# Attention: the negated row maxima reach the query tile by DMA through memory instead of TensorE and VectorE

**Profiler page.** How to read it: one execution, slowest core, us unless ns; L and a number is a source line. 1 busy time by engine, 2 the same in 40 slices (tenths; PEclk the granted TensorE clock), 3 DMA queues, 4 the chain that set the end, 5 groups by cost and what they waited for, 6 DMA issues and landing times. The chain is left out here.

```text
span 5690.8 us, 85460 instructions
## 1 busy us (share of the span) xinstructions
PE 4587.3 (81%) x21250; PEld 2143.5 (38%) x21250; DVE 4838.8 (85%) x8291; ACT 3680.8 (65%) x8896; POOL 1277.9 (22%) x1594
## 2 busy tenths in 40 slices
PE   5777777776878899989899898989989992369996
PEld 2322333223565333323333333333333320258885
DVE  5888888886655699999999999999999996677777
ACT  4555555553243499989899998999989991123331
POOL 2555454553300111111111111111111113200100
PEclk8888888889989799999999999999999996589998
DMA  1000000000001301101011101011010101000000
GB/s 54 1 0 1 0 0 0 0 0 32 23 6 34 78 1 14 14 13 14 4 14 14 15 12 15 3 15 14 12 15 3 14 3 34 0 17 11 14 8 30
DMA packets 113929, 78.84 MB, mean 14 GB/s; under 512 B 73059, under 2 KB 109414, under 8 KB 109942
## 3 DMA queue, kind: packets, MB, share of 16 engines
q1 hardware_dynamic: 112774, 73.81, 6.6%
q10 hardware_dynamic: 720, 0.05, 0.0%
HBM read 52.86 MB, written 20.97 MB: 13 GB/s over the span
## 5 line engine op out<-in xcount | busy, mean ns | idle before, releaser
L1449 DVE TENSOR_REDUCE a_neg_c<-a_S 128x1 f32<-128x512 f32 x4096 | 2492.3, 681 | 62.1 <-PE a_S L1499 55.0
L1423 ACT ACTIVATE a_S<-a_S,a_neg_c 128x512 f32<-128x512 f32 (+3 forms) x2304 | 1525.8, 667 | 100.5 <-DVE a_neg_c L1449 97.3
L1499 PE MATMUL a_S<-a_k,a_q 96*128 96x512 bf16 x4096 | 1291.0, 394 | 242.3 <-ACT a_S L1423 160.2
L1433 ACT ACTIVATE a_prob<-a_B 128x512 f32<-128x512 f32 (+3 forms) x2304 | 1322.0, 601 | 155.3 <-PE a_B L1513 153.9
L1513 PE MATMUL a_B<-a_q,a_k 99*128 99x512 bf16 (+3 forms) x2304 | 795.1, 367 | 63.3 <-ACT a_prob L1433 42.2
L1499 PEld LDWEIGHTS a_S<-a_k,a_q 96*128 96x128 bf16 x4096 | 344.9, 99 | 1115.9 <-ACT a_S L1423 880.3
L217 POOL TENSOR_TENSOR m_h<-m_h,m_crep 128x1024 f32<-128x1024 f32 x256 | 611.5, 2389 | 603.0 <-ACT m_h_end L320 600.4
L520 PE MATMUL m_Y<-m_h,ident 128*128 128x512 f32 x1024 | 587.3, 703 | 134.4 <-POOL m_h L217 98.5
L410 DVE TENSOR_TENSOR_SCAN m_h<-m_dA,m_h_end,m_dBx 128x512 f32<-128x512 f32 x512 | 627.7, 1268 | 15.1 <-ACT m_dA L306 4.6
L1385 POOL TENSOR_TENSOR a_prob<-a_prob,a_keep 128x128 f32<-128x128 f32 x512 | 228.4, 456 | 1724.6 <-ACT a_prob L1433 1720.3
L1423 ACT ACTIVATION_READ_ACCUMULATOR a_S<-a_S,a_neg_c 128x1 f32 x2304 | 567.3, 246 | 0.0
(11 more groups left out here) (305 smaller groups left out, 6376.8 us busy)
## 6 DMA issues: line engine op xcount, KB each, us to landing
parts<-p_parts SPq DMA_DIRECT2D x48, 256.0 KB, 2.5
a_q<-parts SPq DMA_DIRECT2D x96, 128.0 KB, 6.4
a_k<-parts SPq DMA_DIRECT2D x96, 128.0 KB, 7.1
X<-in_L_attn_x SPq DMA_DIRECT2D x4, 1024.0 KB, 17.2
tail_x<-in_x_tiles SPq DMA_DIRECT2D x8, 512.0 KB, 4.0
z<-a_z SPq DMA_DIRECT2D x16, 256.0 KB, 4.5
o_z<-z SPq DMA_DIRECT2D x8, 512.0 KB, 3.9
out<-X SPq DMA_DIRECT2D x8, 512.0 KB, 3.0
```

Of the source, the lines that this page charges most:

```text
L1423: nc.scalar.activation(ps, ps, ACT.Exp, bias=neg_c[:, b, i, c:c + 1], accum_out=sums_c[:, b, i, c:c + 1]).then_inc(low_summed, 1)
L1433: nc.scalar.activation(prob[:, x % RING, 0:w], ring_bank("block", x)[:, 0:w], ACT.Exp).then_inc(prob_ready, 1)
L1449: nc.vector.tensor_reduce(neg_c[:, b, i, c:c + 1], S[S_BANK[x]][:], AX.X, ALU.max, negate=True).then_inc(unit_max, 1)
L1499: nc.tensor.matmul(S[S_BANK[x]][:], q[0:QK_ROWS, b, i * P:(i + 1) * P], k[0:QK_ROWS, b, c * KC:(c + 1) * KC], start=True, stop=True).then_ ...
```

**Starting point.**

| | us |
|---|---|
| median of 3 runs | 5695.57 (5686.56 to 5702.28) |
| the profiled execution's own time | 5692.58 |
| its span in the profile | 5690.8 |
| PE busy | 4587.3 (81%) |
| DVE busy | 4838.8 (85%) |
| ACT busy | 3680.8 (65%) |
| POOL busy | 1277.9 (22%) |
| row copies (DVE, x128), first to last start | 1979.0 to 4710.7 |

**Reference program.**

```python
def _L1_attn_ref(embedded, Wq, bq, Wk, bk, Wv, bv, gamma, beta):
    H = 16
    q = embedded @ Wq.T + bq          # k, v alike; split into heads of 16
    ...
    qk = jnp.einsum('bhqd,bhkd->bhqk', q, k) / jnp.float32(np.sqrt(s))
    p = jax.nn.softmax(qk, axis=-1)
    p = p * jnp.triu(jnp.ones((s, s), dtype=p.dtype), k=0)
    z = jnp.einsum('bhqk,bhkd->bhqd', p, v)
    ...
    return layernorm(embedded + z) * gamma + beta
```

**Patch.** The three terms are written by GpSimd into a tile with two buffers. SyncE sends them to a small tensor in memory, transposing on the way (128 partitions by 3 by 4 elements of two bytes), waits until they have landed, and sends them from there into the three rows of q (3 rows of 512 elements). The TensorE transposes, the VectorE copies, the bf16 identity and the PSUM bank that a row took in the block ring are gone. SyncE gets an order of its own in `head_order`, in which the row DMAs, the loads and the z store stand; the other engines' orders are computed anew by it. The start value of the semaphore `low_summed` is 512 instead of 1.

```diff
+LOW_FREE = 512
...
-    kinds = {"pe": ("row", "turn", "unit", "block", "value"), "act": ("low", "exp", "weight"),
-             "dve": ("negate", "rowcopy", "zcopy", "zraw", "max", "total"),
-             "pool": ("split", "mask", "lift", "part", "zout", "vnext")}
-    latency = {"pe": 270, "act": 180, "dve": 150, "pool": 150}
-    length = {"unit": 222, "max": 598, "negate": 110, "split": 2500, "row": 260, "rowcopy": 600, "zcopy": 600,
+    kinds = {"pe": ("turn", "unit", "block", "value"), "act": ("low", "exp", "weight"),
+             "dve": ("negate", "zcopy", "zraw", "max", "total"),
+             "pool": ("split", "mask", "lift", "part", "zout", "vnext"),
+             "sp": ("rowdma", "load", "store")}
+    latency = {"pe": 270, "act": 180, "dve": 150, "pool": 150, "sp": 0}
+    length = {"unit": 222, "max": 598, "negate": 110, "split": 2500, "rowdma": 5000, "load": 1200, "store": 100, "zcopy": 600,
...
-        if kind in ("row", "block"):
-            own = at("split", h, x) if kind == "row" else at("rowcopy", h, BLOCKS[x][0])
-            return [own, at(*ring[-NB]) if len(ring) >= NB else 0]
-        if kind == "rowcopy":
-            return [at("row", h, x)]
+        if kind == "block":
+            return [at("rowdma", h, BLOCKS[x][0]), at(*ring[-NB]) if len(ring) >= NB else 0]
+        if kind == "rowdma":
+            return [at("split", h, x)]
...
-        neg3 = sb("neg3", [P, TPC, ROWS], BF16)
+        neg3 = sb("neg3", [P, 2, SPLIT, TPC], BF16)
...
+                def run(kind, h, b, x, p):
+                    if kind == "rowdma":
+                        n = h * NCH + TURN[x]
+                        done = (n + 1) * ROW
+                        sp.wait_ge(neg_split, done)
+                        sp.wait_ge(row_ready, done)
+                        sp.dma_start(rows_dram[b].rearrange("s t p -> p s t"), neg3[:, TURN[x] % 2],
+                                     allow_slow_non_contiguous=True).then_inc(row_kept, 16)
+                        sp.wait_ge(row_kept, done)
+                        sp.dma_start(q[QK_ROWS:, b, x * CH:(x + 1) * CH],
+                                     rows_dram[b].rearrange("s t p -> s (t p)")).then_inc(row_ready, 16)
+                    elif kind == "load":
+                        if not isinstance(h, int) or 0 < h < H - 1:
+                            rows = bass.ds(h * HD + HD, HD)
+                            sp.wait_ge(valued, FREE + h * NQ)
+                            load(1 - b, rows)
+                    elif kind == "store":
+                        head = bass.ds(h, 1)
+                        sp.wait_ge(z_out, FREE + h + 1)
+                        sp.dma_start(z_dram[head].rearrange("o (i p) d -> p (o i) d", p=P),
+                                     z[:, b]).then_inc(z_stored[b], 16)
...
-                        pool.wait_ge(neg_T, FREE + n)
-                        top, mid, low = (neg3[:, :, QK_ROWS + s] for s in range(SPLIT))
+                        if not isinstance(n, int) or n > 1:
+                            pool.wait_ge(row_kept, (n - 1) * ROW)
+                        top, mid, low = (neg3[:, TURN[x] % 2, s] for s in range(SPLIT))
...
-                    elif kind == "rowcopy":
-                        dve.wait_ge(neg_T, FREE + h * NCH + TURN[x] + 1)
-                        nc.vector.tensor_copy(q[QK_ROWS:, b, x * CH:(x + 1) * CH],
-                                              ring_bank("row", x)[QK_ROWS:ROWS, :]).then_inc(row_ready, 1)
...
-                    elif kind == "row":
-                        pe.wait_ge(neg_split, h * NCH + TURN[x] + 1)
-                        wait_ring(pe, kind, h, p, x)
-                        for t in range(TPC):
-                            last = nc.tensor.matmul(ring_bank(kind, x)[0:ROWS, t * P:(t + 1) * P], neg3[:, t, :],
-                                                    identb[:], start=True, stop=True)
-                        last.then_inc(neg_T, 1)
                     elif kind == "block":
                         g, kb, r = BLOCKS[x]
                         w = block_width(x)
-                        pe.wait_ge(row_ready, FREE + h * NCH + TURN[g] + 1)
-                        wait_ring(pe, kind, h, p, x)
-                        nc.tensor.matmul(ring_bank(kind, x)[:, 0:w], k[:, b, kb * P:(kb + 1) * P],
+                        if x == 0 or BLOCKS[x - 1][0] != g:
+                            pe.wait_ge(row_ready, (h * NCH + TURN[g] + 1) * ROW + ROW)
+                        wait_for(pe, prob_ready, h if x >= NB else h - 1, NBL, (x - NB) % NBL + 1)
+                        nc.tensor.matmul(B[x % NB][:, 0:w], k[:, b, kb * P:(kb + 1) * P],
                                          q[:, b, g * CH:g * CH + w], start=True, stop=True).then_inc(block_scored, 1)
...
+        rows_dram = nc.dram_tensor("max_rows", (2, SPLIT, TPC, P), BF16, kind="Internal").ap()
```

More of the change, by code:

```diff
@@ L1113, in head_order @@
 def head_order():
-    HEADS, ANCHOR = 6, {"pe": ("unit", 0), "act": ("low", LOWS[0]), "dve": ("max", 0), "pool": ("split", GROUPS[0])}
-    kinds = {"pe": ("row", "turn", "unit", "block", "value"), "act": ("low", "exp", "weight"),
-             "dve": ("negate", "rowcopy", "zcopy", "zraw", "max", "total"),
-             "pool": ("split", "mask", "lift", "part", "zout", "vnext")}
-    latency = {"pe": 270, "act": 180, "dve": 150, "pool": 150}
-    length = {"unit": 222, "max": 598, "negate": 110, "split": 2500, "row": 260, "rowcopy": 600, "zcopy": 600,
+    HEADS, ANCHOR = 6, {"pe": ("unit", 0), "act": ("low", LOWS[0]), "dve": ("max", 0), "pool": ("split", GROUPS[0]),
+                         "sp": ("rowdma", GROUPS[0])}
+    kinds = {"pe": ("turn", "unit", "block", "value"), "act": ("low", "exp", "weight"),
[4 more added lines that the diff above has]
+    length = {"unit": 222, "max": 598, "negate": 110, "split": 2500, "rowdma": 5000, "load": 1200, "store": 100, "zcopy": 600,
               "turn": 450, "zraw": 200, "mask": 450, "lift": 900, "weight": 400, "part": 900, "total": 1100,
@@ L1130, in head_order @@
     once, blocks, quads, units = [0], range(NBL), range(NQ), range(NU)
-    each = {"unit": units, "max": units, "low": LOWS, "negate": GROUPS, "split": GROUPS, "row": GROUPS,
-            "rowcopy": GROUPS, "block": blocks, "exp": blocks, "value": quads, "zcopy": GROUPS, "turn": GROUPS,
+    each = {"unit": units, "max": units, "low": LOWS, "negate": GROUPS, "split": GROUPS, "rowdma": GROUPS, "load": once,
+            "store": once, "block": blocks, "exp": blocks, "value": quads, "zcopy": GROUPS, "turn": GROUPS,
             "zraw": GROUPS, "mask": DIAGONAL, "lift": once, "weight": once, "part": once, "total": once,
@@ L1164, in needs @@
         if kind == "split":
-            return [at("negate", h, x), at("row", *items["row"][place[kind] - 1]) if place[kind] else 0]
-        if kind in ("row", "block"):
-            own = at("split", h, x) if kind == "row" else at("rowcopy", h, BLOCKS[x][0])
-            return [own, at(*ring[-NB]) if len(ring) >= NB else 0]
-        if kind == "rowcopy":
-            return [at("row", h, x)]
+            return [at("negate", h, x), at("rowdma", *items["rowdma"][place[kind] - 1]) if place[kind] else 0]
+        if kind == "block":
+            return [at("rowdma", h, BLOCKS[x][0]), at(*ring[-NB]) if len(ring) >= NB else 0]
+        if kind == "rowdma":
+            return [at("split", h, x)]
         if kind == "exp":
@@ L1189, in needs @@
                 "total": [at("part", h, 0), at("zraw", h, GROUPS[-1])], "zout": [at("total", h, 0)],
-                "vnext": [at("value", h - 1, NQ - 1)]}[kind]
+                "vnext": [at("value", h - 1, NQ - 1)],
+                "load": [at("value", h - 1, NQ - 1)], "store": [at("zout", h, 0)]}[kind]
     free, order = dict.fromkeys(kinds, 0), {eng: [] for eng in kinds}
@@ L1209, in head_order @@
         order[eng].append((kind, h, x))
-        if kind in ("row", "block"):
-            ring.append(("rowcopy" if kind == "row" else "exp", h, x))
+        if kind == "block":
+            ring.append(("exp", h, x))
     steady = {}
@@ L1220, in head_order, with attend @@
     return steady
-def attend(nc, sem, V, ident, a, parts_dram, z_dram):
+def attend(nc, sem, V, ident, a, parts_dram, z_dram, rows_dram):
     with ExitStack() as ctx:
@@ L1237, in attend @@
         sel = sb("sel", [P, VW])
-        identb = sb("identb", [P, P], BF16)
         prob = sb("prob", [P, RING, CH])
@@ L1256, in attend @@
         zacc = ctx.enter_context(nc.psum_tensor("a_zacc", [P, CH], F32))
-        const_ready, const_loaded, identb_ready, pool_own, vh_ready = (
-            sig("const_ready"), sig("const_loaded"), sig("identb_ready"), sig("pool_own"), sig("vh_ready"))
+        const_ready, const_loaded, pool_own, vh_ready = (
+            sig("const_ready"), sig("const_loaded"), sig("pool_own"), sig("vh_ready"))
         loaded = [sig(f"loaded{b}") for b in range(2)]
@@ L1262, in attend @@
```

(30 more changed lines are left out.)

**Estimate beforehand.** VectorE was taken to set the pace in the attention. From 5695.6 us, minus 80 for removed row copies, plus 13 for the shared queue and a less even order, came about 5628 us, range 5595 to 5700.

**After the run.** The kernel now needs 15.1% more time.

| | before | after |
|---|---|---|
| median, us | 5696.66 (5686.56 to 5702.28, 4 runs) | 6550.8 (6545.57 to 6571.87, 4 runs) |
| span in the profile, us | 5690.8 | 6545.6 |
| mean granted TensorE clock | 0.913 | 0.846 |
| VectorE busy, us | 4838.8 | 4760.6 |

The ratio is 1.1509, with a 95% interval of 1.1478 to 1.1539: 854 us slower.

The account below looks back on a forecast made before the run.

Parts of the forecast that it names:

- What bounds the attention: In the attention, VectorE sets the pace, idle only 8.4 us before 595 maxima in 400 us; TensorE isn't the limit.
- What the removal is worth: On VectorE in the attention, removing 128 row copies at 0.60 to 0.70 us each saves 77 to 89 us.
- What the two DMAs take: Per group, first DMA 3 to 3.5 us, second 2 to 2.5, both with the wait between 5.5 to 6 us.
- That the row is there when TensorE reaches its first block: At a pair's first block, the row should be ready, with the order allowing 5 us for both DMAs.
- The way to the other side: Row DMAs take 10 us, TensorE stands some 3 us before each of 64 pairs: about 5805 us; chance of slower 0.14.
- What the first DMA does to the other engines: During the row write in the attention, the prediction gave no cost for disturbing the other engines.
- The load of q and k beside the row DMAs: Once per head, 7.1 us loads share the queue; 10 to 15 us allowed for that and a less even order.

**Why the prediction was wrong.**

**What bounds the attention: right.** It said that VectorE sets the pace and that TensorE's transposes are no limit. With the first DMA written in 24-byte pieces, which leaves out the transposition, and all else as in the changed kernel, VectorE did 612 maxima in 400 us where it had done 595, and the time was 5595.9 us against 5705.6 for the kernel before.

**What the removal is worth: right in kind, somewhat low.** It put 77 to 89 us on 128 row copies, and 80 in the sum. Without the DMA's delay the gain was 110 us. It lies in the attention: from the first maximum to the last took 2765 us before and 2660 with the 24-byte write, 105 us less. VectorE's recorded busy time fell by 97 us, 89 of them the 128 copies at 697 ns. That the gain is above the 77 to 89 us was not taken apart further; the new order may have part in it.

**What the two DMAs take: wrong, and this step decided.** It estimated 3 to 3.5 us for the first, the transposing write to memory, and 2 to 2.5 for the second, the read back into q, from a store of 4,096 pieces of 64 bytes that lands in 4.5 us, as if time went by the number of pieces. The second was near (2.2 to 3.5 us); the first took 15.6 us in the median of 128, 13.8 to 17.3. The number and the size of the pieces were not what counted: the same 1,536 two-byte pieces, put 64 bytes apart, landed in 3.7 us. In the z store each piece had 64 bytes of memory to itself; here 32 pieces shared them, which the store's row could not show.

**That the row is there when TensorE reaches its first block: wrong, as it rests on the step before.** The order was computed with 5 us for both DMAs, and they took 18. TensorE waited 667 us for rows, 10.4 us before each of 64 pairs, and VectorE and ScalarE ran dry behind it. That is the main cause of the result, 6550.8 us: with a write that lands in 1.5 us, order and semaphores unchanged, the time fell by 955 us, to 5595.9; and with nine idle writes behind that fast one, so that the rows came as late again, it rose to 6494.3.

**The way to the other side: named, and priced too low.** The prediction's way to a slower kernel was this very mechanism, with 10 us for the two DMAs of a group, 3 us of waiting per pair of groups and 5805 us in all. The waits were three times as long, and a wait costs more than its length. The 955 us are 667 of waiting and 288 more, 4.5 us per pair. Some 160 of the 288 come with such waits whatever the write: two kernels had late rows but no dense two-byte write to memory, one by nine idle writes behind a fast one, one by a transposition on the way back into q, and they lost 158 and 162 us beside their waits of 740 and 774 us. In that time the engines fill up again and TensorE runs at its 1.2 GHz level: in one case the granted clock was 0.50 to 0.55 in the standstill, and 0.50 for another 4 us of full work. How it divides between the two was not measured.

**What the first DMA does to the other engines: put at nothing without a reason, and wrong.** The other 130 us (an estimate, the difference of those sums) go with the dense write itself. While it was out, signals between the engines came late: 30 maxima of VectorE began over 1 us, up to 5.9, after their scores were made and the engine was free, where in the kernel before none began over 0.2 us late. With the order computed for 17 us in place of 5, the wait for the rows fell to 75 us, but such late starts rose to 81 maxima (235 us) and 86 exponentials (274 us), and the time was still 6260.2 us.

**The load of q and k beside the row DMAs: no main part.** It allowed 10 to 15 us for the shared queue and a less even order. In the run with the 24-byte write, with the same loads on the same queue, the time was below the forecast even without the 13 us that stood for it, so no cost of it can be seen. A slow write right behind the loads is slower still: with the order computed for 17 us, 14 writes came there and took 19.8 to 25.4 us.

**What to carry to other kernels.**

A small transfer on a path that others wait for is priced by the time until it is reported landed, not by its bytes, pieces or busy DMA engines; a transposition by DMA in adjacent two-byte pieces is to be timed by itself before an order is built on it. Where engines work in a fixed order, the allowance written for a latency is a promise: some 3 us beyond it cost 76 us here, and 13 us cost 955. A longer allowance is no cure for a transfer that also holds up the signals between engines: it won back less than a third. A wait whose releaser in the profile makes no sense is worth a look at the times themselves. For such a detour, pieces kept apart in the target, or longer ones, were fast: 24 bytes per partition landed in 1.5 us, and the gain of 110 us was then there. But that write left the transposition out, and the spaced writes were never read back; the variants that put the right values into the rows took 6260.2 us and more. Whether a detour can be both fast and right was not tried.

**What the runs showed of the hardware.**

- A write of 1,536 two-byte pieces to memory is reported landed after 3.7 us with the pieces 64 bytes apart, after 6.8 us at 8 bytes, after 15.6 us side by side (medians of 128; the last 13.8 to 17.3); 128 pieces of 24 bytes, the same 3 KB, take 1.5 us. In the slow case the packets are over in 1 us and nothing is recorded for the 11 us and more that follow.
- The opposite direction is no way out: 1,536 two-byte pieces gathered from memory into adjacent places of three SBUF rows took 18.1 us in the group looked at, 16.4 at the least.
- While a side-by-side write was out, instructions that waited for another engine's signal began up to 8.0 us late (with the order for 17 us, 81 maxima and 86 exponentials over 1 us late, all during such writes). With spaced pieces, 24-byte pieces or the gather into SBUF none began over 0.24 us late.
- A transfer with such a write close behind it on the queue is late too: the z store took 13.1 us to land in the changed kernel, where the next write follows 1.3 to 2.6 us later, against 4.5 before, with the same 4,096 pieces. With the order for 17 us the next write follows 8 to 16 us later, and the store takes 4.7 us.
